# A cross-attention and expert layer: transfers in another order at the start, one rotation moved ahead of the first slot, one matmul group and five expert stretches placed otherwise at the hand-over

**Trace summary.** One profiled execution on the slowest core, in us unless ns is written; L12 is line 12 of the kernel. 1 busy time (PEld: TensorE's weight loads), 2 busy tenths in 40 slices (PEclk: granted clock), 3 DMA queues, 4 the chain that ended last, 5 costly groups with the idle time before them and its releaser, 6 DMA issues.

```text
span 3290.1 us, 46983 instructions
## 1 busy us (share of the span) xinstructions
PE 3254.5 (99%) x17032; PEld 2360.7 (72%) x17032; DVE 2484.3 (76%) x4460; ACT 1264.4 (38%) x3590; POOL 1845.2 (56%) x1548
## 2 busy tenths in 40 slices
PE   7999999999999999999999999999999999999999
PEld 4777777777777777777777777777777777764444
DVE  5778878787878878787878788787878787764443
ACT  3443433434343434333443434343434434342322
POOL 6755646464655556474646565554746465434444
PEclk9999999999999999999999999999999999999999
DMA  6557564545445454645454454545454544447664
GB/s 236 204 203 209 154 203 137 189 155 178 161 163 177 153 190 138 203 137 191 153 178 160 166 174 156 189 137 203 139 193 150 181 159 139 158 159 280 228 225 162
DMA packets 182261, 581.45 MB, mean 177 GB/s; under 512 B 18832, under 2 KB 33168, under 8 KB 161296
## 3 DMA queue, kind: packets, MB, share of 16 engines
q1 hardware_dynamic: 179728, 575.30, 51.2%
q0 software_dynamic: 2304, 3.15, 0.7%
HBM read 516.19 MB, written 68.48 MB: 178 GB/s over the span
## 4 chain that ended last, share of the span: by engine, by line
PE 95%; DMA 2%; DVE 1%; POOL 1%; ACT 1%; SPq 0%; issue 0%; POOLq 0%
PE ps_q L1339 11%; PE ps_q L1252 8%; PE ps_q L1253 8%; PE ps_q L1254 8%; PE ps_out L1252 7%; PE ps_out L1254 7%; PE ps_out L1253 7%; PE ps_big L1252 5%; PE ps_big L1253 5%; PE ps_big L1254 5%; PE ps_big L1484 5%; PE ps_s L1356 4%; PE ps_s L1363 3%; PE ps_s L1252 2%; PE ps_s L1498 2%; PE ps_s L1254 2%
## 5 line engine op out<-in xcount | busy, mean ns | idle before, releaser
L646 POOL TENSOR_TENSOR rot<-rot,turned 128x512 f32<-128x512 f32 x768 | 979.9, 1290 | 1120.3 <-DVE turned L1150 957.4
L1114 DVE TENSOR_TENSOR acc<-ps_out,acc 128x512 f32<-128x512 f32 x507 | 350.3, 691 | 152.7 <-PE ps_out L1254 140.0
L826 ACT ACTIVATE probs<-ps_s,neg_max 128x128 f32<-128x128 f32 x1024 | 360.5, 371 | 180.5 <-DVE neg_max L1118 180.5
L821 ACT ACTIVATE q_hi<-ps_q 128x512 fp32r<-128x512 f32 x253 | 151.4, 598 | 718.8 <-PE ps_q L1254 718.8
L1252 PE MATMUL ps_out<-v_ring,ctx_hi 128*128 128x512 f32 x1014 | 408.1, 402 | 0.4 <-DVE acc L1114 0.4
L1252 PE MATMUL ps_q<-xt_hi,wq_ring 128*128 128x512 f32 x1012 | 396.0, 391 | 2.2 <-ACT xt_hi L741 2.2
L1254 PE MATMUL ps_out<-v_ring,ctx_lo 128*128 128x512 f32 x1014 | 396.3, 391 | 0.0
L1253 PE MATMUL ps_out<-v_ring,ctx_hi 128*128 128x512 f32 x1014 | 395.7, 390 | 0.0
L1253 PE MATMUL ps_q<-xt_lo,wq_ring 128*128 128x512 f32 x1012 | 394.7, 390 | 0.0
L1254 PE MATMUL ps_q<-xt_hi,wq_ring 128*128 128x512 f32 x1012 | 394.3, 390 | 0.0
L1339 PE MATMUL ps_q<-rot,qr_w 128*64 128x512 f32 x1536 | 360.4, 604 | 7.1 <-POOL rot L646 5.5
(11 more groups left out here) (172 smaller groups left out, 6599.7 us busy)
## 6 DMA issues: line engine op xcount, KB each, us to landing
wq_ring<-wq_split SPq DMA_DIRECT2D x240, 512.0 KB, 3.3
v_ring<-v_split SPq DMA_DIRECT2D x120, 1024.0 KB, 4.8
kcq_ring<-kcq_split SPq DMA_DIRECT2D x240, 384.0 KB, 3.1
wide<-weight_rows SPq DMA_DIRECT2D x16, 2048.0 KB, 9.2
acc<-x_dram SPq DMA_DIRECT2D x32, 512.0 KB, 4.1
attended<-acc SPq DMA_DIRECT2D x32, 512.0 KB, 5.2
y<-attended SPq DMA_DIRECT2D x16, 1024.0 KB, 6.2
kept<-attended SPq DMA_DIRECT2D x16, 1024.0 KB, 11.5
```

The source lines that it names most:

```text
L646: nc.gpsimd.tensor_tensor(rot[:, at, j], rot[:, at, j], turned[:, j], ALU.add).then_inc(rot_sum, 1)
L826: last = nc.scalar.activation(probs[:, side, b], ps_s[side][:, b * P:(b + 1) * P], ACT.Exp, bias=neg_max[:, side, b:b + 1], accum_out=row_ ...
L1114: nc.vector.tensor_tensor(acc[:, b], out_bank(t.n, b)[:], acc[:, b], ALU.add).then_inc(acc_added, 1)
```

**Timings so far.**

| what | value |
|---|---|
| time, median of three runs | 3292.27 us (3291.55 to 3293.27) |
| profiled execution, its own time | 3292.13 us |
| profiled execution, span of the core | 3290.1 us |
| mean granted TensorE clock | 0.997 |
| PE busy over the span | 3254.5 us (99%) |
| PE busy and granted clock, 10 to 20 us | 7.81 of 10 us, 0.83 |
| the same, 30 to 40 us | 8.22 of 10 us, 0.83 |
| the same, 60 to 80 us | 12.87 of 20 us, 0.83 |
| the same, 155 to 2900 us, in the stretches looked at | all of it, 1.00 |
| the same, 2900 to 3000 us | 94.11 of 100 us, 0.98 |
| DMA engines' mean busy share, 10 to 20 us | 1.03, 403 GB/s |
| first product of the queries (slot 0) starts at | 14.94 us |

**Task.**

```python
# x (64, 128, 512), ctx (64, 128, 128); 16 heads, K = 128, D_C = 128, D_CQ = 384, R = 64; 8 experts, FF = 128, 2 of 8 per row
h     = layernorm(x)
q_hk  = (h @ Wq.T).reshape(B, S, 16, 128)
q_big = rope(einsum('bshk,hkq->bshq', q_hk, w_kc_q))          # over 384
kv_r  = rope(ctx)                                             # over 128
q_r   = einsum('bshq,hqr->bhsr', q_big, W_qr)
k_r   = einsum('bld,hdr->bhlr', kv_r, W_kr)
attn  = softmax(einsum('bhsr,bhlr->bhsl', q_r, k_r))
ctx_c = einsum('bhsl,bld->bhsd', attn, kv_r)
x     = x + einsum('bhsd,hkd->bhsk', ctx_c, w_kc_kv) ... @ Wo.T
y     = layernorm(x)
top, selected = top_k(y @ router_w.T, 2); top = softmax(top)
x     = x + sum over the 2 selected e of top_e * ((silu(y @ w1[e]) * (y @ w3[e])) @ w2[e])
```

**Change tried.**

- The order of the first transfers: the identity comes first; `qr_w` (the weights of the reduced queries) is loaded in two parts, the first pair of heads in slot 0 and the rest in slot 1; the four blocks of `acc` are loaded in slot 1; the first pair's raw value weights come behind the first three stores of split weights; `tab_kv` comes earlier.
- TensorE's unread transposes: 20 ahead of the first rows' transposes, and 6 behind them.
- The rotation of group 0's context on GpSimd: ahead of slot 0 instead of in slot 1, from a buffer of its own in the memory of `y` (first used in slot 12) instead of the shared `kvt`.
- Slot 1's second value product is placed at the slot's end, as slot 0's is.
- The hand-over: in slot 128 the key product stands behind the scores (it stood behind the third output product); five `up` stretches instead of four run before the drain slots, the added one in slot 129 between the last output product and the transposes of the probabilities; the second group's rows for the experts are loaded in slot 129 instead of at the first drain slot.

```diff
...
 QUERIES_FIRST = (2, STEPS)
-AHEAD = {STEPS: 1, STEPS + 1: 2, STEPS + 2: 1}
-WARM = 8
+AHEAD = {STEPS: 1, STEPS + 1: 3, STEPS + 2: 1}
+WARM, WARM_BEHIND = 20, 6
 EPS = 1e-5
...
+        y_at = here()
         y = sb("y", [P, GB, D])
...
+        first_kv = sb_at("first_kv", [P, 2, GB, DC], fp32, y_at)
+
         w13_e = sb_at("w13_e", [P, E, 2, KT, FF], bf16, base)
...
         first_x_loaded = [sem(f"first_x_loaded{b}") for b in range(GB)]
+        qr_rest_loaded = sem("qr_rest_loaded")
         qr_loaded, kr_loaded, v_raw_loaded = sem("qr_loaded"), sem("kr_loaded"), sem("v_raw_loaded")
...
                     return range(0)
-                return range(0, AHEAD[STEPS] + AHEAD[STEPS + 1]) if self.n == STEPS + 1 else self.units()
+                return range(0, 3) if self.n == STEPS + 1 else range(3, 5) if self.n == STEPS + 2 else self.units()
...
             def load_kv(g):
-                if g == 1:
-                    sp.wait_ge(kv_roped, 1)
-                else:
-                    sp.wait_ge(kvt_lo_done, max(g, 1))
+                sp.wait_ge(kvt_lo_done, g)
                 sp.dma_start(kv_raw, kv_groups[g]).then_inc(kv_loaded, 16)
...
                     load_wide(0)
+                    load_rows(1)
                 if t.n == SLOTS:
...
                     if following < GROUPS:
-                        at_least(sp, up_done, E * (following - 1))
-                        load_rows(following)
+                        if following > 1:
+                            sp.wait_ge(up_done, E * (following - 1))
+                            load_rows(following)
                         at_least(sp, hidden_done, E * (following - 1))
...
                     return
-                if t.p in (0, 2) and t.has_next_group():
+                if t.p in (0, 2) and t.has_next_group() and t.n > 0:
                     load_x_rows(t.g + 1, t.p // 2)
-                if t.p == 5 and t.has_next_group():
-                    load_scales(t.g + 1)
                 if t.p == 4 and t.has_next_group():
...
                 load_wq(t, 1)
+                if t.n == 0:
+                    sp.dma_start(qr_w[:, 0:2], qr[:, 0:2]).then_inc(qr_loaded, 16)
+                if t.p == 5 and t.has_next_group():
+                    load_scales(t.g + 1)
                 if t.splits(0):
...
                     load_turned(t.g + 1)
-                if t.n == 1:
-                    load_kv(0)
-                if t.p == (2 if t.g == 0 else 1) and t.has_next_group():
+                if t.p == 1 and t.has_next_group():
                     load_kv(t.g + 1)
...
                     store_v(t.pair(2))
-                    if t.splits(1) and t.n >= 3:
-                        load_v_raw(t.pair(1))
                 if ends_group:
...
                 if t.n == 0:
+                    load_x_rows(1, 0)
                     load_v_raw(1)
+                if t.n == 1:
+                    sp.dma_start(qr_w[:, 2:H], qr[:, 2:H]).then_inc(qr_rest_loaded, 16)
+                    for half in range(2):
+                        load_acc(0, half)
+                if t.splits(2) and t.splits(1) and t.n >= 3:
+                    load_v_raw(t.pair(1))
                 if t.p == 4 and t.has_next_group():
...
+            sp.dma_start(ident[:], ident_in).then_inc(ident_loaded, 16)
             for b in range(GB):
...
                 sp.dma_start(wq_raw[:, side, 1], wq[side]).then_inc(wq_loaded[side], 16)
-            sp.dma_start(ident[:], ident_in).then_inc(ident_loaded, 16)
             for side in range(2):
...
             sp.dma_start(kr_raw[:], kr).then_inc(kr_loaded, 16)
-            sp.dma_start(qr_w[:], qr).then_inc(qr_loaded, 16)
-            load_v_raw(0)
-            for half in range(2):
-                load_acc(0, half)
+            sp.dma_start(tab_kv[:], rope_kv).then_inc(consts_loaded, 16)
+            sp.dma_start(first_kv[:, 0], kv_groups[0]).then_inc(kv_loaded, 16)
             for side in range(2):
...
             store_kcq(0, 0)
-            sp.dma_start(tab_kv[:], rope_kv).then_inc(consts_loaded, 16)
+            load_v_raw(0)
             over_slots(sp, slot)
...
                 half = DC // 2
+                raw, turn = (first_kv[:, 0], first_kv[:, 1]) if g == 0 else (kv_raw, kv_turn)
                 cos = tab_kv[:, 0:1, :].broadcast_to([P, GB, DC])
...
                 at_least(pool, kv_lo_done, g)
-                nc.gpsimd.tensor_tensor(kv_next[:], kv_raw, cos, ALU.mult).then_inc(kv_part, 1)
+                nc.gpsimd.tensor_tensor(kv_next[:], raw, cos, ALU.mult).then_inc(kv_part, 1)
                 for to, of in ((0, half), (half, 0)):
                     sin = tab_kv[:, 1:2, to:to + half].broadcast_to([P, GB, half])
-                    nc.gpsimd.tensor_tensor(kv_turn[:, :, to:to + half], kv_raw[:, :, of:of + half], sin,
+                    nc.gpsimd.tensor_tensor(turn[:, :, to:to + half], raw[:, :, of:of + half], sin,
                                             ALU.mult).then_inc(kv_part, 1)
                 pool.wait_ge(kv_part, 3 * (g + 1))
-                nc.gpsimd.tensor_tensor(kv_next[:], kv_next[:], kv_turn, ALU.add).then_inc(kv_roped, 1)
+                nc.gpsimd.tensor_tensor(kv_next[:], kv_next[:], turn, ALU.add).then_inc(kv_roped, 1)
...
                     split_lo(t.pair(-1), 2)
-                if t.n == 1:
-                    pool.wait_ge(consts_loaded, 32)
-                    rotate_context(0)
                 if t.p == 3 and t.has_next_group():
...
             nc.gpsimd.tensor_tensor(kr_lo[:], kr_raw[:], kr_hi[:].bitcast(fp32), ALU.subtract).then_inc(kr_lo_done, 1)
+            pool.wait_ge(consts_loaded, 32)
+            rotate_context(0)
             over_slots(pool, slot)
...
+            def take_k_r(t):
+                if not t.runs(1):
+                    return
+                act.wait_ge(k_r_done, t.n)
+                nc.scalar.activation(k_r[:], ps_q[:, :].rearrange("p (b l) -> p b l", b=GB), ACT.Copy).then_inc(k_r_ready, 1)
+
             def take_q_r(t):
...
                     return
+                if n == STEPS:
+                    take_k_r(t)
                 if n == STEPS + 1:
...
                 if n == STEPS + 2:
-                    silu_of(3)
+                    silu_of(4)
                 if t.runs(0):
...
                     v_hi(t, 0)
-                if t.runs(1):
-                    act.wait_ge(k_r_done, n)
-                    nc.scalar.activation(k_r[:], ps_q[:, :].rearrange("p (b l) -> p b l", b=GB),
-                                         ACT.Copy).then_inc(k_r_ready, 1)
+                if n != STEPS:
+                    take_k_r(t)
+                if n == STEPS + 1:
+                    silu_of(2)
                 if p == 0 and t.has_group():
...
                     take_probs_t(t, 1)
-                if t.value_pair() is not None and n > 0:
+                if t.value_pair() is not None and n > 1:
                     v_hi(t, 1)
...
                     split_hi(t.pair(-1), 2)
-                if n == 0:
+                if n in (0, 1):
                     v_hi(t, 1)
...
                 if n == STEPS + 1:
-                    silu_of(2)
+                    silu_of(3)
...
                 if n == STEPS + 2:
-                    gate(3)
+                    gate(4)
                 if t.runs(1):
...
                     rest_of_probs_t(t, 1)
+                if n == STEPS + 1:
+                    gate(2)
                 behind_probs(t)
...
                 if n == STEPS + 1:
-                    gate(2)
+                    gate(3)
                 behind_context(t)
...
                 return last
+
+            def warm_up(many):
+                for _ in range(many):
+                    nc.tensor.transpose(ps_big[0][:, 0:P], ident[:], ident[:])
...
                     pe.wait_ge(qr_loaded, 16)
+                if t.written_out and t.n == 2:
+                    pe.wait_ge(qr_rest_loaded, 16)
                 pe.wait_ge(k_r_ready, t.n)
...
                 if n == STEPS + 2:
-                    up(3)
+                    up(4)
                 out_product(t, 0)
...
                 beside_scores(t)
+                if n == STEPS:
+                    pe.wait_ge(q_r_ready, STEPS - 1)
+                    keys(t)
                 out_product(t, 1)
...
                     v_product(t, 0)
-                keys(t)
+                if n != STEPS:
+                    keys(t)
                 out_product(t, 3)
+                if n == STEPS + 1:
+                    up(2)
                 if t.queries_first():
...
                     transpose_probs(t, 1)
-                if t.value_pair() is not None and n > 0:
+                if t.value_pair() is not None and n > 1:
                     v_product(t, 1)
...
                 if n == STEPS + 1:
-                    up(2)
+                    up(3)
                 if t.runs(2):
...
                 expand(t, 1)
-                if n == 0:
+                if n in (0, 1):
```

(4 more changed lines are left out.)

**Predicted.** TensorE was taken to bound the kernel, its middle unchangeable. Start 11.5 us plus hand-over 4 us made 15.5 us, to 3276.8 us; predicted 3277, 8 in 10 between 3269 and 3285, chance of faster 0.88.

**Outcome.** The kernel needs nearly the same time, 0.14% less.

| | before | changed |
|---|---|---|
| time, median of 18 runs each | 3291.87 us (3289.22 to 3295.11) | 3287.03 us (3285.69 to 3288.97) |
| ratio to before | | 0.9986 (95%: 0.998 to 0.9992) |
| profiled execution, span | 3290.1 us | 3286.9 us |
| PE busy | 3254.5 us | 3255.6 us |

What follows compares the result with a forecast made beforehand.

Steps and rivals of the forecast that it cites:

- the start: Slots 0 to 2 and the work ahead of them: earlier first query product, shorter waits and less low clock, together 11.5 us.
- the hand-over: Into the experts: early rows' load removes 2.4 us, fifth stretch covers 1.9 us for probabilities; 4 us together, keys first included.
- out of the crowded queue: Slot 0: with `qr_w` and `acc` moved away, the next raw weights land earlier; part of the 2.5 us counted there.
- the strongest way to the other side: Postponed `qr_w` and `acc` hold back slot 1's and slot 2's weights; stalls only move and lower the clock again: 3293 us.
- First query product 1.5 us earlier: Before slot 0: with the identity first, unread transposes overlap the loads; first query product, at 14.94 us, comes 1.5 us earlier.
- The clock behind the transposes, 0.7 us: After the first rows' transposes: the six unread passes behind them may spare part of the half-clock stretch, 0.7 us.
- slot 0's wait, 2.5 us: Slot 0: up to 4.0 us lost to VectorE's `turned`; raw weights land earlier but VectorE's chain stays, so 2.5 us gained.
- The rotation in slot 2, 5 us: Slot 2: ending the 5.5 us wait for `rot` and the low clock behind gives 8.1 us together, taken as 5.
- the bound that the prediction named: Slot 2: ScalarE's late copy of the keys bounds part of the rotation's 8.1 us, so 5 was taken.
- The moved value product, 1.3 us in slot 1: Slot 1: its second value product, placed at the slot's end, gives about 1.3 us.
- smaller waits: At the start: other, smaller waits give 0.5 us.

**Why the prediction was wrong.**

The prediction took 11.5 us off the start and 4 off the hand-over. The hand-over came and gave more than that, and the start gave nothing.

**The main cause: bulk transfers were moved ahead of the weights that the next slots wait for.** All plain transfers go through one queue in the written order. The change took 1.34 MB of the reduced queries' weights and 1 MB of the accumulators out of the first transfers and put them at the end of slot 1, right ahead of slot 2's loads of raw query weights. Those loads then took 11.1 us to land instead of 5.0; ScalarE sat 6.1 us in front of them and copied the keys only afterwards, and TensorE idled 9.5 us in slot 2, where it had idled 5.5 before; the next twelve matmuls took 4.94 us, still mostly at the lower clock (5.39 before, 2.79 at the upper level). With all but 192 KB of the bulk issued behind the weights the kernel took 3281.15 us instead of 3287.03. The Trainium skill, "DMA: Bandwidth & Descriptors", section "Queues, rings and completion order", says that each DMA engine consumes a ring's descriptors in ring order. The trace agrees: the same 256 KB took 11.1 us behind 2.9 MB and 5.5 us with 2.2 MB of that issued later.

**The second cause is of the same kind.** The load of the next group's first rows was moved from the start of slot 0 to its end, from 16.4 to 33.9 us. VectorE, which takes its work in order, sat 3.0 us in front of them, and TensorE 4.5 us in front of VectorE. With that load back at its old place, and nothing else undone, the kernel took 3283.60 us instead of 3287.03. With both orders mended it took 3277.37 us. That this is the forecast time, 3277, is luck: the terms came out otherwise and their errors cancelled, as the end of this section shows.

**The step that failed** is that moving `qr_w` and `acc` "out of the crowded queue" was counted as a gain for slot 0 and at no price for slots 1 and 2. The bytes were not saved, only moved. The runs show a price of 5.9 us for that (3287.03 to 3281.15 with most of the bulk put behind), and 3.4 us for the rows' load. The prediction did name this as the strongest way to the other side, with both mechanism and a time (3293 us), but gave it no weight in the sum and left it outside the range. The price could have been read from the trace before: the queue moved 403 GB/s when full, so 2.4 MB are an estimated 6 us, and the landing of the weights grew by 6.1 us. The moved load of the rows was in the diff, and neither the list of changes nor the prediction considered it.

**Point by point, the rest:**

- First query product 1.5 us earlier: it came 1.4 us earlier (14.94 to 13.58).
- The clock behind the transposes, 0.7 us, and slot 0's wait, 2.5 us: slot 0 became 4.5 us shorter, but about 2 us of that came from moving the rows' load out of it, which slot 1 paid for. With that load back slot 0 was 2.2 us shorter than before (2.7 with both orders mended), and the longest wait for `turned` 3.2 us instead of 4.0. The 0.7 us for the clock are not shown: with only the hand-over changed, and so the start as before, one execution had the upper level at 10 to 20 us, and slot 0 was 19.0 us long as before, because the wait for `turned` was 5.4 us instead of 4.0.
- The rotation in slot 2, 5 us, the largest term, was too large: the wait for GpSimd is gone, and a longer one stood in its place. With both orders mended slot 2 took 24.3 us instead of 26.9 before, 2.6 less; there TensorE still waits 3.6 us for the copy of the keys, the bound that the prediction named but did not work out. It stands in the trace of the kernel before:

```profile
64.12 0.64 ACT L880 ACTIVATE k_r<-ps_q 128x512 f32<-128x512 f32 x1
```

That copy ended at 64.76 us, and the twelve matmuls started at 67.38, so the rotation alone held them 2.6 us. How much of the 2.6 us gained is the rotation's was not run by itself.
- The moved value product, 1.3 us in slot 1: its wait of 1.8 us is gone, but slot 1 got little from it. It took 17.4 us with only the rows' load back and 18.3 with both orders mended, where a 1.0 us wait for `wo_raw` had come up; it was 18.3 before.
- The hand-over, 4 us: with it alone the kernel took 3286.76 us, 5.5 less than before. The mechanism was right and the term too small. Left out was the clock, as the twelve expert matmuls behind the wait for the rows had taken 4.27 us, much of it at the lower level, and take 2.75 without that wait. In the kernel before:

```profile
2963.38 1.25 PE L1484 MATMUL ps_q<-rows_e,w_e 128*128 128x512 bf16 x4 [2.39 <-DMA rows_e<-turned_rows]
2964.42 4.27 PE L1484 MATMUL ps_big<-rows_e,w_e 128*128 128x512 bf16 x12
```

Together: with the two orders mended the start gives 9.4 us (3286.76 to 3277.37) of the 11.5 that were counted. The traces of the kernel with both orders mended and of the kernel before, one execution each, part the whole gain: 4.3 us up to slot 1 (4.7 counted), nothing in slot 1 (1.3), 2.6 in slot 2 (5), 2.0 from slot 3 to the scores near 2830 us (0.5, as smaller waits; waits for `v_ring` are 1.2 of it) and 6.5 at the hand-over (4). That is 15.2 us of 15.5 with only the first term near its size.

**What to carry to other kernels.**

A load that is moved to a later place in a shared queue is not removed: look at what stands behind it there, how many bytes it puts ahead at the queue's full rate, and which engine waits for the next thing to land. Put bulk that is needed late behind the small loads that are needed next. Where an engine takes its work in order, one late load that matters little (rows for the next group, weights for the next slot) holds back the copy that the matmul engine needs.

**What was not expected of the hardware.**

- A wait of 3.4 us still cost the clock: with the bulk behind the weights, the twelve reduced-query matmuls behind it took 5.39 us, no less than the 5.39 behind 5.5 us of waiting in the kernel before, and 2.79 us at the upper level. With both orders mended they took 4.36 us behind 3.6 us of waiting. Cutting a wait by a third may thus give back little more than the wait. The Trainium skill, "TensorE: Matmul & The Clock Gate", section "HAM oscillation — how this bites in real kernels", says that a wait for a transfer can make the next block of matmuls start at the half rate. The trace agrees for a wait on ScalarE's copy, with 5.39 us against 2.79.
- The clock at the start differs between executions of the same instructions, so the unread transposes are not shown to hold it. In the kernel with only the rows' load back, the instructions up to the first queries are those of the changed kernel (1.00 there), yet the windows show the lower level within 10 to 20 us:

```profile
10.00:20.00 10.00, 9.53 (x42) 8.05 (x43) 3.97 (x7) 5.12 (x10) 9.04 (x8) 0.83 1.04 367
```

With only the hand-over changed, the start is that of the kernel before (0.83 there), with its eight transposes, and the same stretch stood at the upper level:

```profile
10.00:20.00 10.00, 8.54 (x39) 7.44 (x38) 3.62 (x6) 5.17 (x9) 7.62 (x7) 1.00 1.03 411
```
